# Graph attention over 4096 nodes: next block's first weights ahead of a block's divisors, last block in halves, last group's masked maxima spread over weight tiles

## The diff under test

The order of work on VectorE changes: in every block but the first, weights 0 to 2 are made before the divisors of the block before. The lists are judged in the last block ahead of its ninth tile. In the last block TensorE does the last four tiles for the first four row tiles, then for the others; divisors, elu and store are made for each half. In the first block the eight share steps of the last group stand one ahead of each of tiles 10 to 17, with finish_group ahead of tile 18 and scale ahead of tile 20; TensorE's work for that group moves from tiles 18 to 21 to tiles 22, 24, 25 and 26. SyncE waits for the last stores after its branch, not before.

```diff
@@ sync: the last stores
-            for h in range(2):
-                sp.wait_ge(out_stored[h], 16 * (NS // 2 + (h == b)))
+            def all_stored():
+                for h in range(2):
+                    sp.wait_ge(out_stored[h], 16 * (NS // 2 + (h == b)))
             sp.wait_ge(redo_known, 1)
             with sp.If(sp.value_load(redo[0:1, 0:1], min_val=0, max_val=1)):
+                all_stored()
...
+            all_stored()
@@ scalar: the last block
-            act.wait_ge(divisor_ready, NS)
             act.wait_ge(out_ready, NS - 2)
-            for i in range(HB, SB):
-                take_low(s, i)
-            act.drain()
-            act.wait_ge(low_ready, 1)
-            act.activation(elu[:, b, 0, 0:HB], elu[:, b, 0, 0:HB], ACT.Exp).then_inc(low_exp, 1)
-            act.activation(elu[:, b, 0, HB:SB], elu[:, b, 0, HB:SB], ACT.Exp, scale=-1.0).then_inc(high_exp, 1)
-            for i in range(HB, SB):
-                last = take_high(s, i)
-            last.then_inc(high_ready, 1)
+            for h in range(2):
+                act.wait_ge(half_divisor, h + 1)
+                for i in range(HB * h, HB * h + 2):
+                    last = take_low(s, i)
+                last.then_inc(low_ready, 1)
+                act.wait_ge(high_ready, h + 1)
+                for i in range(HB * h + 2, HB * (h + 1)):
+                    take_low(s, i)
+                act.drain()
+                act.activation(elu[:, b, 0, HB * h:HB * (h + 1)], elu[:, b, 0, HB * h:HB * (h + 1)], ACT.Exp, scale=-1.0).then_inc(half_exp, 1)
@@ tensor: the last group's steps
-                if j == 18:
+                if j == 22:
                     turn_h2(NG - 1)
-                if j == 19:
+                if j == 24:
                     make_s(NG - 1)
-                if j == 20:
+                if j == 25:
                     make_t(NG - 1)
-                if j == 21:
+                if j == 26:
                     make_Wh(NG - 1)
@@ tensor: the blocks behind the first (attend takes first and end of the row tiles)
-                for j in range(T):
-                    attend(s, j)
+                for j in range(T if s < NS - 1 else T - WB):
+                    attend(s, j).then_inc(w_used, 1)
+            for h in range(2):
+                for j in range(T - WB, T):
+                    last = attend(NS - 1, j, HB * h, HB * (h + 1))
+                last.then_inc(half_summed, 1)
             pe.wait_ge(lost_ready, 1)
-            pe.wait_ge(high_ready, 1)
-            pe.matmul(p_grp[0:1, 0:1], lost_row[:, 0:1], ones[:, 0:1], start=True, stop=True).then_inc(lost_sum, 1)
+            pe.wait_ge(att_free, NS - 1)
+            pe.matmul(p_lost, lost_row[:, 0:1], ones[:, 0:1], start=True, stop=True).then_inc(lost_sum, 1)
@@ vector: new functions
+            def judge_lists():
+                then(V.tensor_reduce(n_group[:], n_over[:].rearrange("p (g q) -> p g q", q=GR), axis=X, op=ALU.add))
...
+                V.tensor_reduce(lost_row[:, 0:1], lost[:], axis=X, op=ALU.max)
+            def divide_half(h):
+                s, b = NS - 1, (NS - 1) % 2
+                tiles = slice(SB * s + HB * h, SB * s + HB * (h + 1))
+                dve.wait_ge(half_summed, h + 1)
+                then(V.tensor_copy(dens[:, tiles].rearrange("p (b h) -> p b h", b=2),
+                                   att[b][:, 2 * h:2 * h + 2, 0:2 * D1].rearrange("p b (h c) -> p b h c", h=2)[:, :, :, D]))
+                V.tensor_scalar(rden[:, tiles], dens[:, tiles], LEAST_DEN, None, ALU.max)
...
+                V.reciprocal(rden[:, tiles], rden[:, tiles])
+                if h:
+                    V.tensor_reduce(lost_row[:, 1:2], n_range[:], axis=X, op=ALU.add)
+                dve.drain()
+                V.tensor_scalar(neg_rden[:, tiles], rden[:, tiles], -1.0, None, ALU.mult).then_inc(half_divisor, 1)
+                if h:
+                    then(V.tensor_scalar(lost_row[:, 1:2], lost_row[:, 1:2], float(2 * T), None, ALU.not_equal))
+                    V.tensor_tensor(lost_row[:, 0:1], lost_row[:, 0:1], lost_row[:, 1:2], ALU.add).then_inc(lost_ready, 1)
@@ vector: the blocks
-                if j == 9:
+                if j == 7:
                     last_own(T - 1)
-                if j == 12:
-                    for k in range(SHARED):
-                        share(NG - 1, k)
+                if 10 <= j < 10 + SHARED:
+                    share(NG - 1, j - 10)
+                if j == 10 + SHARED:
                     finish_group(NG - 1)
+                if j == 12 + SHARED:
                     scale(NG - 1)
...
-            divide(0)
             for s in range(1, NS):
...
                 for j in range(T):
+                    if j == WB - 1:
+                        divide(s - 1)
+                    if s == NS - 1 and j == T // 4:
+                        judge_lists()
                     weigh(s, j)
-                divide(s)
@@ vector: behind the last block
-            for i in range(HB):
...
-            dve.drain()
-            for h, ready in ((0, low_exp), (1, high_exp)):
+            for h in range(2):
                 half = slice(HB * h, HB * (h + 1))
+                divide_half(h)
+                for bank in (2 * h + 1, 2 * h):
+                    if bank == 2 * h:
+                        dve.wait_ge(low_ready, h + 1)
+                    for i in range(2 * bank, 2 * bank + 2):
+                        t = SB * s + i
+                        last = V.tensor_scalar(elu[:, b, 1, i, :], att[b][:, bank, i % 2 * D1:i % 2 * D1 + D], rden[:, t:t + 1], 0.0,
+                                               ALU.mult, ALU.max)
+                    if bank > 2 * h:
+                        last.then_inc(high_ready, 1)
+                dve.drain()
+                then(V.tensor_tensor(elu[:, b, 1, half], elu[:, b, 1, half], x_sb[:, SB * s + HB * h:SB * s + HB * (h + 1), :], ALU.add))
                 if h:
-                    dve.wait_ge(high_ready, 1)
...
+                    dve.wait_ge(lost_sum, 1)
+                    V.tensor_scalar(redo[:], p_lost, 0.5, None, ALU.is_gt).then_inc(redo_known, 1)
+                dve.wait_ge(half_exp, h + 1)
                 V.scalar_tensor_tensor(elu[:, b, 2, half], elu[:, b, 0, half], -1.0, elu[:, b, 1, half],
                                        ALU.add, ALU.add).then_inc(half_out, 1)
-            V.tensor_scalar(g_col[:], dens[:], LEAST_DEN, None, ALU.is_ge)
...
-            V.tensor_scalar(redo[:], p_grp[0:1, 0:1], 0.5, None, ALU.is_gt).then_inc(redo_known, 1)
```

More of the change, by code:

```diff
@@ L134, in gnn_layers @@
         lost = sb("lost", [P, 2 * T + NG])
+        in_range = sb("in_range", [P, 2, T])
+        n_range = sb("n_range", [P, 6])
         lost_row = sb("lost_row", [P, 2])
@@ L196, in gnn_layers @@
         b_small = p_grp
+        p_lost = psA[0:1, 0:1]
         x_in = [sem(f"x_in{c}") for c in range(XC)]
@@ L257, in gnn_layers @@
         high_ready = sem("high_ready")
-        low_exp = sem("low_exp")
-        high_exp = sem("high_exp")
+        half_summed = sem("half_summed")
+        half_divisor = sem("half_divisor")
+        half_exp = sem("half_exp")
         half_out = sem("half_out")
@@ L626, in take_low @@
             def take_low(s, i):
-                act.activation(elu[:, s % 2, 0, i, :], att[s % 2][:, i // 2, i % 2 * D1:i % 2 * D1 + D], ACT.Relu,
+                return act.activation(elu[:, s % 2, 0, i, :], att[s % 2][:, i // 2, i % 2 * D1:i % 2 * D1 + D], ACT.Relu,
                                scale=neg_rden[:, SB * s + i:SB * s + i + 1])
@@ L845, in _, with attend @@
             turn_counts(NG - 1)
-            def attend(s, j):
+            def attend(s, j, first=0, end=SB):
                 n = T * s + j
                 pe.wait_ge(w_ready, n + 1)
-                for i in range(SB):
+                for i in range(first, end):
                     last = pe.matmul(att[s % 2][:, i // 2, i % 2 * D1:(i % 2 + 1) * D1], weights[:, n % WB, i * P:(i + 1) * P],
@@ L853, in attend @@
                                      skip_group_check=True)
-                last.then_inc(w_used, 1)
+                return last
             pe.wait_ge(T_copied, CT * T)
@@ L880, in _ @@
                     pe.wait_ge(grp_copied, 4 * (j // GR + 1))
-                attend(0, j)
+                attend(0, j).then_inc(w_used, 1)
             pe.wait_ge(first_used, NB * T)
@@ L1307, in weigh @@
                                        lam[:, j:j + 1], M[:, s % 2, :, j, :], ALU.max, ALU.mult).then_inc(w_ready, 1)
+            def judge_lists():
+                then(V.tensor_reduce(n_group[:], n_over[:].rearrange("p (g q) -> p g q", q=GR), axis=X, op=ALU.add))
+                V.tensor_tensor(n_over[:], n_over[:], counts[:, :, 1], ALU.subtract)
+                V.tensor_tensor(lost[:, T:2 * T], sign_sum[:], counts[:, :, 0], ALU.not_equal)
+                then(V.tensor_scalar(lost[:, 2 * T:], n_group[:], float(SHARED), None, ALU.is_gt))
```

(23 more changed lines are left out.)

## What the kernel has to compute

```python
def step(carry, a):                      # layer 0: maximum over neighbours
    mask = a != 0
    m = jnp.max(jnp.where(mask[:, :, None], x[None, :, :], neg), axis=1)
    return carry, jnp.where(jnp.any(mask, axis=1)[:, None], m, 0)

# layer 1: graph attention
Wh = h @ W
e = jax.nn.leaky_relu(Wh @ a[:128] + (Wh @ a[128:]).T, 0.2)
attention = jax.nn.softmax(jnp.where(adj > 0, e, -9e15), axis=1)
out = jax.nn.elu(attention @ Wh)

h = jnp.maximum(layernorm(x), 0);  x = x + layer0(h, adj)
h = jnp.maximum(layernorm(x), 0);  x = x + layer1(adj, h, W, a)
```

## Baseline

| | before |
|---|---|
| median of three runs | 728.8 us |
| profiled execution, its time | 728.91 us |
| profiled execution, its span | 727.1 us |
| granted TensorE clock, mean | 0.969 |
| busy PE / DVE / ACT / POOL | 635.6 / 620.0 / 434.2 / 334.7 us |
| chain that ended last | PE 50%, DVE 28%, ACT 11%, issue 6% |

### One profiled run, no edit

The page is one execution under the profiler, slowest core; times in us unless marked ns, Lnnn a source line. Parts: engine busy times, 40 slices in busy tenths (PEclk is TensorE's granted clock), DMA queues, the critical chain, the costliest instruction groups (busy, mean ns, idle before and its releaser), DMA issues.

```text
span 727.1 us, 21374 instructions
## 1 busy us (share of the span) xinstructions
PE 635.6 (87%) x8679; PEld 573.8 (79%) x8679; DVE 620.0 (85%) x1878; ACT 434.2 (60%) x527; POOL 334.7 (46%) x343
## 2 busy tenths in 40 slices
PE   0599999899999999998999977779989989989992
PEld 0478887787878778787787867779989988988991
DVE  5967989999999999999999999995498769759764
ACT  4889999999899898997998955342020020011001
POOL 5007677677677675776776766400031022005000
PEclk9979999999999999999999996989999999999997
DMA  9857749649568487388496376200231061001001
GB/s 319 296 215 269 279 150 393 239 155 380 191 243 302 176 316 285 115 313 333 139 329 249 115 294 223 79 1 1 78 155 31 1 232 30 2 1 30 1 1 32
DMA packets 35607, 127.07 MB, mean 175 GB/s; under 512 B 6144, under 2 KB 18688, under 8 KB 31408
## 3 DMA queue, kind: packets, MB, share of 16 engines
q1 hardware_dynamic: 23328, 105.52, 38.7%
q0 software_dynamic: 9056, 18.56, 8.4%
q10 hardware_dynamic: 3120, 1.57, 0.7%
HBM read 104.60 MB, written 21.04 MB: 173 GB/s over the span
## 4 chain that ended last, share of the span: by engine, by line
PE 50%; DVE 28%; ACT 11%; issue 6%; DMA 3%; DVEq 1%; ACTq 0%; POOL 0%; POOLq 0%
PE psB L851 13%; PE psA L851 12%; PE psB L734 11%; DVE weights L1305 7%; DVE acc L982 5%; DVE row_max L1140 4%; PE psA L705 4%; ACT arena L485 3%; ACT arena L472 3%; PE psA L695 3%; ACT arena L479 3%; DMA G<-h_rows,idx 2%; PE psB L717 2%; PE psB L722 2%; DVE acc L1121 2%
## 5 line engine op out<-in xcount | busy, mean ns | idle before, releaser
L424 POOL DMA_INDIRECT G<-h_rows,idx x256 | 265.8, 1038 | 141.7 <-issue 110.3
L734 PE MATMUL psB<-h,arena 128*128 128x128 bf16 x3072 | 216.4, 221 | 11.9 <-DVE acc L982 9.9
L1305 DVE SCALAR_TENSOR_TENSOR weights<-r_all,lam,arena 128x1024 f32<-128x1024 f32 x128 | 178.9, 1428 | 38.8 <-PE psA L851 21.4
L734 PEld LDWEIGHTS psB<-h,arena 128*128 128x128 fp8e4 x3072 | 182.0, 99 | 29.1 <-DVE acc L982 20.6
L982 DVE TENSOR_TENSOR acc<-acc,psB 128x512 f32<-128x512 f32 x224 | 152.3, 680 | 22.4 <-PE psB L734 19.9
L485 ACT ACTIVATE arena<-psA 128x1024 fp8e4<-128x1024 f32 x128 | 132.8, 1037 | 10.0 <-PE psA L705 10.0
L851 PE MATMUL psA<-Whg,weights 128*128 128x129 f32 x1024 | 123.2, 284 | 14.2 <-DVE weights L1305 14.2
L851 PEld LDWEIGHTS psA<-Whg,weights 128*128 128x128 f32 x1024 | 121.5, 200 | 16.5 <-issue 14.6
L479 ACT ACTIVATE arena<-psA 128x1024 fp8e4<-128x1024 bf16 x128 | 130.4, 1031 | 5.6 <-PE psA L695 4.1
L851 PE MATMUL psB<-Whg,weights 128*128 128x129 f32 x1024 | 115.6, 275 | 7.0 <-DVE weights L1305 7.0
L851 PEld LDWEIGHTS psB<-Whg,weights 128*128 128x128 f32 x1024 | 114.7, 192 | 7.9 <-issue 5.5
(11 more groups left out here) (160 smaller groups left out, 598.2 us busy)
## 6 DMA issues: line engine op xcount, KB each, us to landing
arena<-in_adj SPq DMA_DIRECT2D x32, 2048.0 KB
maskT_rows<-arena SPq DMA_DIRECT2D x32, 512.0 KB
arena<-maskT_rows SPq DMA_DIRECT2D x4, 4096.0 KB, 14.3
G<-h_rows,idx POOLq DMA_INDIRECT x256
x_sb<-in_x SPq DMA_DIRECT2D x4, 512.0 KB, 6.3
h_rows<-r_all ACTq DMA_DIRECT2D x3, 512.0 KB, 8.0
out<-h SPq DMA_DIRECT2D x3, 512.0 KB, 3.2
h_rows<-r_all SPq DMA_DIRECT2D x1, 512.0 KB, 4.2
```

The lines of the kernel that those rows point to most:

```text
L424: pool.indirect_dma_start(own_rows[:, b, k, :], None, h_ext, bass.IndirectOffsetOnAxis(ap=idx[:, b, k:k + 1], axis=0), bounds_check=N + P ...
L734: last = pe.matmul(p_G[c % 2][:, s * P:(s + 1) * P], first[:, t % 2, j, :], h3[:, j, part, :], start=part == 0, stop=part == 2)
L1305: V.scalar_tensor_tensor(weights[:, n % WB, :].rearrange("p (i r) -> p i r", i=SB), r_all[:, SP_ROWS * s:SP_ROWS * (s + 1)].rearrange("p ( ...
```

## Measured

| | before | after |
|---|---|---|
| median | 729.98 us (4 runs) | 710.13 us (4 runs, 708.81 to 710.83) |
| profiled execution, time / span | 728.91 / 727.1 us | 708.81 / 707.1 us |
| granted TensorE clock, mean | 0.969 | 0.977 |
| busy PE / DVE | 635.6 / 620.0 us | 632.7 / 617.1 us |

The account below looks back on a forecast made before the run. TensorE was taken to bound attention at about 1.79 us a tile, so only its waits and the chain behind its last matmul could be won: 4.5 + 11 + 5.2 = 20.7 us, 728.8 to 708.0 us, range 703.5 to 715.0.

Parts of the forecast that it names:

- the three places: Where time would be won: attention's first block about 4.5 us, the three block boundaries about 11 us, the tail about 5.2 us.
- The masked maxima of the last group spread over the first block's weight tiles: First block: VectorE's 32 masked maxima, spread over eight tiles at 2.34 us each, gain about 4.5 us of 6.7.
- should still leave a wait of about 1.6 us: First block: finish_group, left in one piece, still makes TensorE wait about 1.6 us, though the lead absorbs most spread work.
- The forecast's account of the lead: First block: TensorE, four buffers ahead at most, has a lead that absorbs most of VectorE's 2.34 us a tile.
- the wait cost clock too: First block: six tiles behind the 4.21 us wait take 13.29 us against 10.8, costing some 2.5 us of clock.
- The divisors put behind the next block's first three weights: Three block boundaries: with three tiles in hand, 2.6 us waits and later ones beside GpSimd go, about 11 us.
- the 10.96 us for six tiles: Attention stage: TensorE's time for six tiles, given beside about 1.79 us a tile, against VectorE's 1.28 us a tile.
- Judging the lists inside the last block: Last block: judging the lists adds some 2 us to VectorE, within its lead.
- The last block's output in halves and the judging gone from behind it: Tail: redo at +4.0 us behind the last matmul instead of 9.3 us, gaining about 5.2 us.
- The 5.3 us from the flag to the end: Tail: the 5.3 us from redo to the end of the span stay.
- The way to the other side: First block: brief stops keep the clock at half for 22 tiles, adding 39 us, ending at 752 us; slower given 0.03.

## Looking back

### Why the prediction came out as it did

It said 708 us with a range of 703.5 to 715; measured were 710.13 us, where the kernel before had 729.98 beside it. The direction, the size and the three places were right. The main cause is that TensorE, which bounds attention at about 1.79 us a tile, no longer stands waiting for VectorE there (some 16.6 us, with the clock that one wait cost and the restarts), and that less is done in sequence behind its last matmul (5.0 us). Step by step:

- **The masked maxima of the last group spread over the first block's weight tiles, "about 4.5 us of 6.7".** The term was mis-sized: 6.8 us went, in the changed kernel and with the spread maxima alone (724.74 us, ratio 0.9914). The step that failed is that finishing the group, left in one piece, "should still leave a wait of about 1.6 us". VectorE had the tile behind it ready 1.1 us before TensorE came to it. TensorE's own matmuls for the group before, between its tiles 6 and 10, gave VectorE time there: 8.4 us passed (471.56 to 480.00) for three tiles that alone take 5.4. Without these 3 us TensorE would, by estimate, have come to that tile at 491.3 us and not at 494.4, 2 us ahead of its weights (493.3 us), close to the 1.6 forecast. The forecast's account of the lead does not name this work, and no run took it away. That the wait cost clock too was right: TensorE stood 4.21 us, and five us at a granted clock of 0.50 came behind, for 2.5 us lost.
- **The divisors put behind the next block's first three weights, "about 11 us".** With this alone 11.6 us went from blocks two to four (718.93 us, ratio 0.9844). That both the 2.6 us waits and those beside GpSimd "go" holds but for 0.5 us that stays in each of the last two blocks: 10.1 us of waits went. The other 1.5 us were not counted: TensorE stops twice there and not eight times, and a stop cost 0.24 us beyond its wait. So 11.6 came near 11 partly by luck. The 1.79 us a tile is right for whole blocks (57.18 us for 32 tiles); the 10.96 us for six tiles that the forecast puts beside it make 1.83.
- **Judging the lists inside the last block, "some 2 us to VectorE in the last block, within its lead".** This step failed. It took 5.5 us (647.60 to 653.1), since it stood beside GpSimd's work: two small subtractions took 2.1 us each, until GpSimd's instruction ended. TensorE then waited 2.35 us. With the judging moved twelve tiles later it took 1.7 us, TensorE's wait fell to 0.53 us, and blocks two to four took 1.8 us less (707.1 us, ratio 0.9678). The rows of before had shown the weights slowed beside GpSimd; the prediction counted that for the weights and not for the new instructions set among them.
- **The last block's output in halves and the judging gone from behind it, 5.2 us of tail.** It was 5.0 between the profiled executions of the two kernels. The other kernels with the old tail (14.0 to 14.4 us) and the new one (9.7 us) make it 4.3 to 4.7. The flag came 4.2 us behind the last matmul (forecast 4.0) and not 9.35; 0.8 us of the 4.2 pass before VectorE, still at the first half's output, reads the second half's sums. The 5.3 us from the flag to the end stayed (5.4). With SyncE's wait for the stores put back ahead of its branch the flag came 4.2 us behind the last matmul again, so the late wait is not the cause. Halves and judging were not run apart; in the kernel before the judging took the 3.0 us ahead of the flag, by estimate more than half of the gain.

Added up, 6.8 + 9.8 + 5.0 = 21.6 us went where 20.7 were forecast: a term too small by 2.3 us and a missed cost of 1.8 us nearly cancel, so that the total came so close is in part luck. The medians moved by 19.85 us. The span shows 20.0, as attention began 1.6 us later in that execution, which is within the scatter of the stretch ahead. The way to the other side, a clock that stays at half for the rest of the first block, did not come: the granted clock there was 1.00 from 482 to 494 us.

The Trainium skill, "SBUF — State Buffer", section "Who interferes with whom", states that a VectorE instruction with two SBUF inputs contends with a GpSimd instruction that reads SBUF, and that the port pair they share is an exclusive lock. The trace of the changed kernel agrees: the two subtractions, with two inputs each, began while an instruction of GpSimd ran and ended within 0.1 us of its end, and the instructions with one input among them kept their 0.16 to 0.18 us.

### What to carry to other kernels

Where buffers alternate, put the next block's first work for the bounding engine ahead of the short chain that closes the last block: three tiles in hand took away a 2.6 us wait at each of three boundaries, and most of the later ones. When small work is moved into an overlapped stretch, its price is that of the place, not of the place it came from: look at what GpSimd does there, and move it behind GpSimd's work if it has two tensor inputs. A long run of side work on a feeding engine is best cut into pieces shorter than the lead in buffers, as the wait behind it can cost clock as well (2.5 us behind 4.21 us here).

### What the hardware showed

A wait of about 2.5 us on TensorE sometimes cost clock and sometimes did not. Behind a wait of 2.60 us at the second boundary the kernel before kept its clock:

```profile
591.00:595.00 4.00, 4.00 (x36) 4.00 (x37) 4.00 (x4) 3.61 (x11) 0.24 (x1) 1.00 0.91 364
```

With the spread maxima alone, behind a wait of 2.59 us at the same boundary, it fell:

```profile
583.00:586.00 3.00, 0.41 (x4) 0.27 (x3) 2.38 (x6) 1.82 (x8) 0.00 (x0) 1.00 1.02 416
586.00:590.00 4.00, 4.00 (x24) 4.00 (x24) 4.00 (x4) 3.48 (x11) 0.38 (x1) 0.60 0.85 344
```

In four us 24 matmul instructions ran against 36, and seven tiles took 14.38 us, some 1.8 us more than at 1.79 us a tile. The same difference shows between two executions with the judging beside GpSimd: behind 2.35 us in the changed kernel the clock stayed at 1.00, behind 2.36 us with SyncE's wait for the stores put back it was 0.58 for the next four us, and blocks two to four took 176.6 us, not 174.9.

At the boundaries such a loss need not reach the time. With the spread maxima alone the clock fell behind all three waits (0.65, 0.60 and 0.57 for four us), and yet blocks two, three and four took only 1.1, 0.0 and 0.1 us more than in the kernel before. TensorE, slower there, let VectorE gain, and of the later waits beside GpSimd, 1.55 us in each of the last two blocks before, 0.20 and 0.27 us were left:

```profile
600.35 44.94 PE L851 MATMUL psA<-Whg,weights 128*128 128x129 f32 x400 [0.20 <-DVE weights L1305]
...
662.50 44.94 PE L851 MATMUL psB<-Whg,weights 128*128 128x129 f32 x400 [0.27 <-DVE weights L1305]
```

So a wait at a boundary can cost some 1.8 us of TensorE's time beyond its length, and none of the kernel's where a wait behind it shrinks by as much. What decides whether the clock falls no run here shows.
